# Cross attention: key channels stored by parity, so that stacked keys are read back in four transfers of 32 rows instead of eight of 16

**Profile.** The page is one execution under the profiler, slowest core; times in us unless marked ns, Lnnn a source line. Parts: engine busy times, 40 slices in busy tenths (PEclk is TensorE's granted clock), DMA queues, the critical chain, the costliest instruction groups (busy, mean ns, idle before and its releaser), DMA issues. The chain is left out here.

```text
span 1909.4 us, 57667 instructions
## 1 busy us (share of the span) xinstructions
PE 1851.2 (97%) x13454; PEld 1140.5 (60%) x13454; DVE 1480.2 (78%) x4245; ACT 1132.8 (59%) x3591; POOL 951.3 (50%) x1432
## 2 busy tenths in 40 slices
PE   6899999999998999999999999999999999999998
PEld 3588888888875554444444445545555555555543
DVE  6689999899988943555555556669999999999989
ACT  3688898888976444444444455445555555555543
POOL 4022222222202003666666667656776776767766
PEclk9999999999998999999999999999999999999999
DMA  6788898889843583000000032122222222222201
GB/s 152 141 114 127 124 128 121 121 126 123 124 55 138 223 311 144 26 27 27 27 27 27 14 123 67 45 73 71 73 75 76 75 70 78 75 71 73 76 19 61
DMA packets 192148, 174.22 MB, mean 91 GB/s; under 512 B 51921, under 2 KB 183378, under 8 KB 190034
## 3 DMA queue, kind: packets, MB, share of 16 engines
q1 hardware_dynamic: 189906, 165.06, 39.6%
q0 software_dynamic: 2176, 8.39, 1.3%
HBM read 112.41 MB, written 60.98 MB: 91 GB/s over the span
## 5 line engine op out<-in xcount | busy, mean ns | idle before, releaser
L1503 POOL TENSOR_TENSOR o_side<-o_side,o_tmp 128x256 f32 (+1 forms) x528 | 397.1, 752 | 195.9 <-POOL o_side L1503 72.7
L1272 PE MATMUL e_pv<-e_vw,e_xhi 128*128 (+1 forms) x1600 | 475.9, 379 | 1.2 <-ACT e_out L1195 1.2
L1205 ACT ACTIVATE big<-e_pv,gates 128x128 f32<-128x128 f32 x800 | 228.4, 369 | 280.2 <-PE e_pv L1272 278.7
L1631 ACT ACTIVATE o_tmp<-o_py,gates 128x256 f32<-128x256 f32 x528 | 222.4, 475 | 194.2 <-PE o_py L1703 143.4
L671 ACT ACTIVATE c_ex<-c_sm,c_nmax 100x361 f32<-100x361 f32 x512 | 302.3, 594 | 40.3 <-DVE c_nmax L560 19.3
L1703 PE MATMUL o_py<-o_whi,a_chi 128*128 128x512 f16 x800 | 304.9, 381 | 0.2
L1703 PE MATMUL o_py<-o_wlo,a_chi 128*128 128x512 f16 x800 | 304.4, 380 | 0.0
L1703 PE MATMUL o_py<-o_whi,a_clo 128*128 128x512 f16 x800 | 304.3, 380 | 0.0
L1272 PE MATMUL e_pv<-e_vw,e_xlo 128*128 (+1 forms) x800 | 303.2, 379 | 0.0
L560 DVE CUSTOM_DVE_ANT_0 c_sm<-c_ps,c_mbias 100x361 f32<-100x361 f32 x512 | 270.3, 529 | 38.7 <-PE c_ps L756 32.4
L1138 DVE TENSOR_SCALAR e_acc<-e_pv,gates 128x128 f32<-128x128 f32 x400 | 121.7, 346 | 224.6 <-PE e_pv L1272 224.5
(11 more groups left out here) (164 smaller groups left out, 3150.2 us busy)
## 6 DMA issues: line engine op xcount, KB each, us to landing
qk<-e_out SPq DMA_DIRECT2D x16, 1600.0 KB, 5.2
c_kst<-k_parts SPq DMA_DIRECT2D x256, 90.2 KB, 4.8
a_q<-qk SPq DMA_DIRECT2D x64, 200.0 KB, 2.4
a_k<-qk SPq DMA_DIRECT2D x64, 200.0 KB, 2.4
v<-e_out SPq DMA_DIRECT2D x20, 640.0 KB, 3.3
a_v<-v SPq DMA_DIRECT2D x64, 200.0 KB
c_ctx<-in_ctx_t SPq DMA_DIRECT2D x32, 361.0 KB, 4.1
e_wst<-in_v_w POOLq DMA_DIRECT2D x8, 1024.0 KB, 7.9
```

Of the source, the lines that this page charges most:

```text
L1205: act.activation(tmp[:, hh, e, :], p_v[:, hh, 1, e * PD:(e + 1) * PD], ACT.Copy, scale=gate).then_inc(s_av, 1)
L1272: last = pe.matmul(p_v[:, hh, half, :], a[:, c, bass.ds(t * P, P)], vw[:, bass.ds(col + (w * DC + c) * VW, 512)], start=j == 0, stop=j == ...
L1503: pool.tensor_tensor(side[:, x.t, :], side[:, x.t, :], tmp[:, slot(x, r), j, :], ALU.add).then_inc(s_pool, 1)
L1631: act.activation(tmp[:, slot(x, r), j, :], p_y[:, q, j, :], ACT.Copy, scale=gate).then_inc(s_av, 1)
```

**Old kernel.**

| | us |
|---|---|
| median of 3 runs (lowest to highest) | 1910.89 (1909.07 to 1912.48) |
| profiled execution, its own time | 1911.16 |
| its span, first to last instruction | 1909.4 |
| TensorE busy, whole span | 1851.2 (97%) |
| VectorE, ScalarE, GpSimd busy | 1480.2, 1132.8, 951.3 |
| granted TensorE clock, mean | 0.992 |
| packets, all DMA | 192148 (51921 under 512 B, 183378 under 2 KB) |

**Computes.**

```python
def _L0_xattn_ref(q, k, v, attn_mask, Wq, bq, Wk, bk, Wv, bv, Wo, bo):
    B, S, _ = q.shape
    H, Dh = (NUM_HEADS, D_H)                      # 16, 16
    Q = jnp.einsum('bsd,ed->bse', q, Wq) + bq
    K = jnp.einsum('bsd,ed->bse', k, Wk) + bk
    V = jnp.einsum('bsd,ed->bse', v, Wv) + bv
    Qm = Q.reshape(B, S, H, Dh).transpose(0, 2, 1, 3)
    Km = K.reshape(B, -1, H, Dh).transpose(0, 2, 1, 3)
    Vm = V.reshape(B, -1, H, Dh).transpose(0, 2, 1, 3)
    scores = jnp.einsum('bhqd,bhkd->bhqk', Qm, Km) / jnp.sqrt(jnp.float32(Dh))
    scores = jnp.where(attn_mask[:, None, :, :], scores, fill)
    attn = jax.nn.softmax(scores, axis=-1)
    A = jnp.einsum('bhqk,bhkd->bhqd', attn, Vm)
    ...
x = x + tanh(g_xattn[0]) * xattn(layernorm(x), ctx_1024, ctx_1024, mask, ...)
x = x + tanh(g_ffn[0]) * ffn(layernorm(x), ...)
```

**Change tried.** The rows of Wk and bk are put in another order on the host: first by the parity of the head, then by the channel within the head, then by the head within its parity. The array k_parts in DRAM is now ordered by parity, half, channel and head. A row of kst (one channel of one half, all eight heads of a parity, 8 x 361 float16) is then contiguous in DRAM, and high and low lie one behind the other, so one transfer fills 32 partitions with rows of 5776 bytes; before, one filled 16 partitions, with eight pieces of 722 bytes for each. Four transfers take the place of eight, each after both halves have landed. The two writes of k_parts keep rows of 722 bytes, and kst ends up with the same contents.

```diff
                 for part, done, src, landed in ((0, s_khi, khi, s_kwh), (1, s_klo, klo, s_kwl)):
                     sp.wait_ge(done, DC * (b.n + 1))
-                    sp.dma_start(k_parts[b.par, part, :, :].rearrange("(c p) s -> p c s", p=P),
+                    sp.dma_start(k_parts[b.par, :, part, :, :].rearrange("a p s -> p a s"),
                                  src[:, b.par, :, :]).then_inc(landed[b.par], 16)
                 at_least(sp, s_s, XH * (b.n - 1))
-                for part, landed in enumerate((s_kwh, s_kwl)):
+                for landed in (s_kwh, s_kwl):
                     sp.wait_ge(landed[b.par], 16 * (b.half + 1))
-                    src = k_parts[b.par, part, :, :].rearrange("(j a d) s -> a d j s", a=2, d=XD)
-                    for ab in range(2):
-                        for r in (part, part + 2):
-                            row = 64 * ab + XD * r
-                            sp.dma_start(kst[row:row + XD, b.par, :, :], src[ab]
-                                         ).then_inc(s_kst[b.par], 16)
+                for ab in range(2):
+                    src = k_parts[b.par, ab, :, :, :].rearrange("t (d j) s -> (t d) j s", d=XD)
+                    for pair in range(2):
+                        row = 64 * ab + 2 * XD * pair
+                        sp.dma_start(kst[row:row + 2 * XD, b.par, :, :], src).then_inc(s_kst[b.par], 16)
...
                 if h == 0:
-                    pe.wait_ge(s_kst[b.par], 128 * (b.half + 1))
+                    pe.wait_ge(s_kst[b.par], 64 * (b.half + 1))
                     pe.wait_ge(s_qst[b.par], 128 * (b.half + 1))
...
-    k_parts = scratch("k_parts", [2, 2, D, SK], F16)
+    k_parts = scratch("k_parts", [2, DC, 2, P, SK], F16)
...
+    def keys_first_by_parity(a):
+        return a.reshape(XH // 2, 2, XD, -1).transpose(1, 2, 0, 3).reshape(D, -1)
+
...
-        "wk": turned("L0_xattn_Wk"), "bk": column("L0_xattn_bk"),
+        "wk": np.ascontiguousarray(keys_first_by_parity(arr("L0_xattn_Wk")).T),
+        "bk": np.ascontiguousarray(keys_first_by_parity(arr("L0_xattn_bk")).reshape(DC, P).T),
```

**Effect.** About level: a run takes 0.35% less time than it did.

| | before | after |
|---|---|---|
| median, us | 1911.39 (6 runs, 1909.07 to 1912.7) | 1904.33 (6 runs, 1900.84 to 1905.94) |
| ratio after to before, 95% interval | | 0.9965 (0.9954 to 0.9975) |
| profiled execution, its own time | 1911.16 | 1905.3 |
| its span | 1909.4 | 1903.5 |
| packets, all DMA | 192148 | 161427 |

Faster by 0.35%, which is 6.7 us of 1911.39 (4.8 to 8.8 by the interval). The page of after, busy tenths in 40 slices: the DMA engines have gone from 8 to 9 tenths to about 5 in the cross attention.

What follows compares the result with a forecast made beforehand. TensorE was taken to set the pace from 100 to 545 us, with transfers barely hidden. Of its 4.4 us of context waits 3.5 were counted: 1910.9 - 3.5 = 1907.4 us, expected between 1902 and 1912.

Steps and rivals of the forecast that it cites:

- Transfers are hidden, though barely, and bite only through SyncE's in-order queue: Cross-attention loop, 100 to 545 us: TensorE sets the pace; DMA engines about nine tenths busy, delaying only the context queued last.
- the fewer packets: Key transfers: rows of 722 bytes put together into rows of 5776 leave the queues fewer packets; no time given.
- Four issues fewer, the context 1.8 us sooner, more than the longest stall of 1.5 us: SyncE's queue, each batch: four of eight key issues go, 1.8 us, exceeding TensorE's longest wait for the context's low half.
- What can come back is the 4.4 us of named waits, of which 3.5 were counted: Loop: 58 us of issue go off TensorE's path; only its 4.4 us of c_ctxlo waits in 7 batches can return.
- The discount for full VectorE and ScalarE: Loop: both engines also close to full, so only 3.5 of the 4.4 us were counted as gain.
- The 3.0 us stall between batch 0 and 1 should stay: TensorE's wait on c_ctxlo there follows query stores and transfers, not key transfers, so the change should leave it.
- Long rows could hold up the small packets behind them, the way to a slower kernel: Mask, query and context land later; 0.3 us more context delay over 27 batches costs about 8 us, 1919 us; slower 0.09.
- the largest chance (0.48): Whole kernel: within 0.2% 0.48, against faster by over 0.2% 0.43 and slower 0.09.

**Why the prediction was right in its mechanism and too small in its size.**

**The cause.** The change made the kernel 6.7 us faster (0.9965, 0.9954 to 0.9975), mainly because SyncE spends 1.9 us less of each batch on issuing key transfers, so that the context queued behind them comes in time for TensorE. Before, SyncE, GpSimd and TensorE formed a loop as long as a batch: scores over, eight key issues (3.65 us), eight query issues (3.7), mask, x, context (issued 8.8 or 9.4 us after the start, by the body of the loop), landing 4.1, split 2.4, keys. By these medians that is an estimated 15.3 or 15.9 us, where a batch without a stall takes 15.2 or 15.4; after the change it is 13.2 or 13.6. TensorE was idle for 5.3 of 440 us; after, for 0.5. With the keys left in eight short-piece transfers and only mask, x and context issued ahead of the queries, the kernel took 1900.84 us (0.9952) with the DMA engines 92% busy, and its steady loop was as long as after the change (397.45 and 397.51 us for 26 batches; 404.52 before). So late inputs were the whole of what the change removed there, and DMA engines busy at 92% did not lengthen the loop.

**Transfers are hidden, though barely, and bite only through SyncE's in-order queue: right in the main.** Two runs separate issue count from packets. Four transfers that move the short pieces of before kept the whole gain (1902.02 us, 0.9955). Eight transfers with the long rows kept less than half of it (1907.19 us, 0.9986) and had stalls again, although their DMA share, 57%, was lower than the 62% of the four. What they did keep came with context and key writes that landed 0.2 to 0.3 us sooner. The prediction mentioned the fewer packets but gave them no part in its sum.

**Four issues fewer, the context 1.8 us sooner, more than the longest stall of 1.5 us: right.** The four take 1.71 us for 3.65, and in the same body of the loop the context was issued 7.34 us after the first key transfer where it had been 9.36. The even batches fell to 15.2 us each. With short pieces the four take 2.53 us, so in the kernel as changed the long rows do add to the shorter issue, but the 1.0 to 1.2 us which the context gained without them were already enough.

**What can come back is the 4.4 us of named waits, of which 3.5 were counted: the step that failed.** The steady loop gave back 7.0 us in 26 batches. The 4.4 us were read from the rows of TensorE's matmuls, which name 7 batches. The rows of its weight loads, from the same stretch of the kernel before (us in total, times, longest), were left out:

```profile
PEld c_pp L728 <- ACT c_v L662: 5.3, 10, 0.8
PEld c_pp L728 <- issue: 2.9, 2, 1.7
```

These are the first weight loads of the keys, in 12 batches, and they are the same 12 that came late against the changed kernel, by 0.2 to 1.5 us each. In five of them, late by 0.2 to 0.3 us, the matmul rows show no wait at all. In the other seven the matmul's wait is up to 0.2 us shorter than the batch was late (0.9 us where it was 1.10). The weight load's wait is about 0.1 us longer than the batch was late each time, 8.2 us in all. None of these waits is left after the change. The name c_v in the first row misleads: moving only mask, x and context in the queue removed these waits too, so the late inputs were behind them and not ScalarE. So the matmul rows gave too little, the weight-load rows slightly too much, and TensorE's idle time (5.3 us before, 0.5 after, 4.8 less) too little again; the distance between batches gave the cost. The discount for full VectorE and ScalarE was wrong too: the changed loop is as long as the loops without any stall (397.51 and 397.45 to 397.50 us), so nothing of the gain stuck to them.

**The 3.0 us stall between batch 0 and 1 should stay: missed by about one microsecond.** It was 1.9 us after, and the second batch was 0.7 us earlier, although the first had started 0.3 us later. In the two kernels with the context alone moved ahead the stall was 0.9 us; with mask and x moved too, none was left; four transfers with short pieces had 1.7, eight with long rows 2.4. Why the change shortened it is not settled: no key transfer stands between the query stores and this context, and single issues of 1.3 to 1.5 us stand in one place before and in another after.

**Long rows could hold up the small packets behind them, the way to a slower kernel: did not happen.** The query transfers landed in a median of 2.2 us after and 4.8 before; the context in 3.9 and 4.1.

**What was given back.** By the end of the loop the profiled executions are 7.8 us apart, over the whole span 5.9. Of the 1.9 us, 1.5 belong to a lower granted clock (0.76 for 1.00 over 7 us) in the transition to the experts' stage. Four transfers with short pieces had no such stretch of slow matmuls there (33.15 us for the part that took 34.46 after and 32.98 before), and with the keys as before and mask, x and context ahead there was one again (0.76 over 7 us, 35.3 us for the part). It comes with and without the change, so I take it for a thing of single executions; the one trace of each kernel doesn't prove that.

**The forecast as a whole.** The time, 1904.33 us, lay within 1902 to 1912, but the gain was twice the 3.5 us forecast, and the largest chance (0.48) was on a change within 0.2%, where 0.35% was measured. In the traces the steady loop gave back 3.5 us more than was counted and the start of the stage 0.7, and the 1.9 us lost behind the loop, which I take for chance, brought the result nearer to the forecast.

The Trainium skill ("DMA: Bandwidth & Descriptors", section "Rules for kernel authors") advises to make one large transfer of many small ones, and to issue early and wait late. The traces agree with both for this kernel: the order alone gave 0.9952 (0.9939 to 0.9966), the merging 0.9965 (0.9954 to 0.9975), which are not to be told apart. It also says ("Trainium Kernel Development and Optimization", section "Key Constraints") that issuing from several engines saves only the issue time of the sequencer. Here issue time was just what was short; a second issuing engine wasn't tried.

**What to carry to other kernels.**

Where one engine issues all transfers in order, walk its queue through one iteration: the input whose issue, landing and preparation end last against its deadline sets the price of everything ahead of it. Try the order of the queue by deadline first, as it needs no new layout of the data, and merge transfers second. Then size the stall by how much longer an iteration is than those without a stall, at the same granted clock, and read the waits of weight loads beside those of matmuls; the matmuls' named waits and the idle time gave too little here. Follow an input through the engine that prepares it, since the next thing in that engine's order can take over as the late one.

**What the runs showed of the hardware that I had not expected.**

- The busy share of the DMA engines hangs on the shape of the issue as well as on packets: about 97000 packets in the same stretch made 88.7% with eight transfers of 16 partitions and 61.6% with four of 32. It said nothing on the time: of the kernels without a stall in the loop two were at 49 to 50%, one at 61.6% and one at 91.9%.
- Issue time depends on the shape of a transfer: four of 32 partitions took 1.71 us with whole rows and 2.53 with eight pieces to a row, eight of 16 partitions 3.56 and 3.65.
- A transfer moved ahead in the queue can land later after its issue and still come in time: the context took 6.8 us from issue to landing ahead of the queries, 4.1 behind them.
- The granted clock fell behind some stalls and not behind others. Behind stalls of TensorE of 3.0, 2.4 and 1.9 us between batch 0 and 1 it was at the lower level for about 3.4, 6.8 and 3.4 us; in the kernels with 1.7 us, 0.9 (two kernels) or none it stayed at 1.00 there. A trace of each is too few to say what decides it.
